# Summing two groups of score products on GpSimd, and an earlier place for three loads, in a decoder layer

## The diff under test

A new GpSimd function `sum_keys` adds up the products of the two groups that were multiplied ahead, in place, by halving: 16 + 16 of a head's 32 products, then 8 + 8, 4 + 4, 2 + 2, and a last addition that writes the logits. VectorE's `key_sums` returns after the two products for these groups, for every tile but the first. `sum_keys` for the next tile is called behind the gathers of each tile and ahead of `x2_rstd_of`. The `shift` waits for it. On SyncE, the loads of the own rows of tile 1 and of x1 of tiles 2 and 3 are issued ahead of the four loads of MLP weights and no longer behind them.

```diff
@@ sync
                     if d == 15:
                         sp.wait_ge(misc_ready, START + misc_number(B, "share", 14, False, True) + 1)
                         load_res(0, 0)
+                        load_x1(0, 2)
+                        load_x1(0, 3)
+                        load_own(0, 1)
                         for dst, part in zip(w1_sb, parts):
...
-                    if d == 18:
-                        load_own(0, 1)
-                        load_x1(0, 2)
-                        load_x1(0, 3)
@@ key_sums (VectorE)
+                    if groups == tuple(range(KEYS_AHEAD)) and n:
+                        for g in groups:
+                            multiply(g)
+                        return
                     multiply(groups[0])
@@ shift (VectorE)
-                    dve.wait_ge(k_sum, START + n * (NG + 1) + NG + 1)
+                    dve.wait_ge(k_sum, START + (n + 1) * (NG + 1) - KEYS_AHEAD * n)
+                    if n:
+                        dve.wait_ge(k_ahead, START + n)
@@ gpsimd
+                def sum_keys(b, lt):
+
+                    n = b * TT + lt
+                    pool.wait_ge(k_mul, START + n * (NG + 1) + KEYS_AHEAD)
+                    s = slot(lt, 0)
+                    kk = nb[:, s:s + KEYS_AHEAD, :, 0:D].rearrange("p s n (h d) -> p (s n) h d", h=H)
+                    width = DH // 2
+                    while width > 1:
+                        pool.tensor_tensor(kk[:, :, :, 0:width], kk[:, :, :, 0:width], kk[:, :, :, width:2 * width], ALU.add)\
+                            .then_inc(k_half, 1)
+                        level = DH.bit_length() - 1 - width.bit_length()
+                        pool.wait_ge(k_half, START + (n - 1) * (DH.bit_length() - 2) + level + 1)
+                        width //= 2
+                    pool.tensor_tensor(logits[:, lt % 2, 0:KEYS_AHEAD * GN, :], kk[:, :, :, 0], kk[:, :, :, 1], ALU.add)\
+                        .then_inc(k_ahead, 1)
@@ attention (GpSimd)
                             if k == 1:
                                 weight_values(b, lt, POOL_V_GROUPS[-1:])
+                        if more or lt < TT - 1:
+                            sum_keys(*next_tile(b, lt))
                         if lt % RT == 0 and not early:
                             y_rstds(b - 1, half_)
                         x2_rstd_of(b, lt)
@@ cross_late (GpSimd)
                     if d == 18:
                         for i in range(NG + AHEAD + 4, 2 * NG + AHEAD):
                             gather(0, i)
+                        sum_keys(0, 1)
```

More of the change, by code:

```diff
@@ L403, in decoder_layer @@
             k_mul, k_sum = sem("k_mul"), sem("k_sum")
+            k_half, k_ahead = sem("k_half"), sem("k_ahead")
             max_step, shifted, exp_done = sem("max_step"), sem("shifted"), sem("exp_done")
```

## The computation

```python
Q = heads(query, Wq); K = heads(key, Wk); V = heads(value, Wv)
...
nk = flatK[:, :, idx_table]          # 12 rows for each of 512 queries
nv = flatV[:, :, idx_table]
self_logits = jnp.einsum('bhnd,bhnd->bhn', Q, K) * scale
nbr_logits = jnp.einsum('bhld,bhlnd->bhln', Q, nk) * scale
nbr_logits = jnp.where(causal_mask[None, None], -jnp.inf, nbr_logits)
all_logits = jnp.concatenate([self_logits[..., None], nbr_logits], axis=-1)
w = jax.nn.softmax(all_logits, axis=-1)
all_v = jnp.concatenate([V[:, :, :, None, :], nv], axis=3)
out = jnp.einsum('bhln,bhlnd->bhld', w, all_v)
```

## Where the time went without the edit

| what | before |
|---|---|
| median of 3 runs | 2299.0 us (2291.67 to 2299.38) |
| the profiled execution: its own time, its span | 2284.85 us, 2283.0 us |
| TensorE, VectorE, ScalarE, GpSimd busy, share of the span | 87%, 81%, 46%, 49% |
| mean granted TensorE clock | 0.952 of full speed |
| VectorE busy from 2200 to 2284 us | 1.74 us |
| VectorE's first key product of tile 2 | at 1143.30 us |
| VectorE's wait for gathered rows at L1439, 1500 to 2200 us | 59.5 us in 49 waits |

### One profiled run, no edit

The page is one execution under the profiler, slowest core; times in us unless marked ns, Lnnn a source line. Parts: engine busy times, 40 slices in busy tenths (PEclk is TensorE's granted clock), DMA queues, the critical chain, the costliest instruction groups (busy, mean ns, idle before and its releaser), DMA issues.

```text
span 2283.0 us, 34454 instructions
## 1 busy us (share of the span) xinstructions
PE 1982.2 (87%) x11744; PEld 1042.2 (46%) x11744; DVE 1852.2 (81%) x2416; ACT 1057.4 (46%) x1854; POOL 1127.2 (49%) x1132
## 2 busy tenths in 40 slices
PE   5699999999999999877249998999899899989997
PEld 2244444344444444322025555555555555555655
DVE  7579888889898898878688888888888888888940
ACT  3255555555555555544114444444444444444443
POOL 3325555545364555362554554645645546546520
PEclk9799999999999999989579999999999999999999
DMA  5344343435444443434855756656667567566520
GB/s 185 112 125 130 121 141 117 155 123 158 130 130 157 128 134 128 146 126 150 298 189 208 247 187 230 225 201 239 207 209 257 186 212 242 193 238 226 194 75 19
DMA packets 188809, 392.51 MB, mean 172 GB/s; under 512 B 20692, under 2 KB 82260, under 8 KB 188632
## 3 DMA queue, kind: packets, MB, share of 16 engines
q1 hardware_dynamic: 133336, 188.91, 25.6%
q0 software_dynamic: 55296, 201.35, 25.4%
HBM read 312.33 MB, written 77.59 MB: 171 GB/s over the span
## 4 chain that ended last, share of the span: by engine, by line
DVE 28%; PE 12%; DMA 7%; POOL 6%; issue 5%; SPq 2%; ACT 1%; DVEq 0%; POOLq 0%; ACTq 0%
DVE e_ps L1501 7%; DVE swapped L1448 5%; DMA inputs<-kv_flat,idx_rows 5%; DVE inputs L1439 5%; DVE inputs L1497 4%; PE aux L900 3%; POOL inputs L1696 3%; POOL inputs L1724 2%; PE misc_ps L924 2%; PE o_ps L924 2%; PE rows_ps L860 1%; PE e_ps L860 1%; POOL tree L1622 1%; SPq L575 1%; DMA nodes<-kv_flat 1%
## 5 line engine op out<-in xcount | busy, mean ns | idle before, releaser
L1696 POOL DMA_INDIRECT inputs<-kv_flat,idx_rows x384 | 373.4, 972 | 136.2 <-issue 91.4
L1375 DVE TENSOR_REDUCE neg_max<-rows_ps 128x1 f32<-128x512 f32 x512 | 326.7, 680 | 88.7 <-PE rows_ps L784 85.6
L729 PE MATMUL aux<-inputs 128*128 128x512 f16 x1536 | 358.3, 386 | 32.1 <-POOL inputs L1607 21.5
L900 PE MATMUL aux<-probs,queries 128*128 128x256 f16 x2048 | 357.4, 277 | 0.7 <-issue 0.7
L1724 POOL TENSOR_TENSOR inputs<-inputs,split_up 128x1024 f32<-128x1024 f32 x96 | 182.6, 1916 | 245.0 <-DVE split_up L1485 244.3
L1501 DVE TENSOR_TENSOR e_ps<-e_ps,inputs 128x512 f32<-128x512 f32 x384 | 268.3, 699 | 42.6 <-POOL inputs L1724 20.8
L1102 ACT ACTIVATE probs<-e_ps 128x1024 f32<-128x1024 f32 x256 | 261.9, 1023 | 77.3 <-PE e_ps L816 75.1
L900 PE MATMUL aux<-probs,keys 128*128 128x256 f16 x1024 | 282.5, 276 | 0.0
L729 PEld LDWEIGHTS aux<-inputs 128*128 128x128 f16 x1536 | 151.0, 99 | 218.4 <-POOL inputs L1607 21.5
L1416 DVE TENSOR_TENSOR probs<-probs 128x2048 f32<-128x2048 f32 x96 | 230.4, 2400 | 16.8 <-ACT probs L1102 16.7
L1448 DVE TENSOR_REDUCE swapped<-inputs 128x32 f32<-128x1024 f32 x192 | 229.7, 1212 | 0.0
(11 more groups left out here) (164 smaller groups left out, 3427.3 us busy)
## 6 DMA issues: line engine op xcount, KB each, us to landing
kv_flat<-nodes SPq DMA_DIRECT2D x128, 256.0 KB
nodes<-kv_flat SPq DMA_DIRECT2D x32, 512.0 KB
queries<-qk_dram SPq DMA_DIRECT2D x96, 128.0 KB, 2.7
keys<-qk_dram SPq DMA_DIRECT2D x96, 128.0 KB, 3.0
split_up<-in_pieces SPq DMA_DIRECT2D x40, 256.0 KB
inputs<-in_xT SPq DMA_DIRECT2D x8, 1024.0 KB, 6.3
inputs<-in_ctxT SPq DMA_DIRECT2D x8, 1024.0 KB, 7.6
qk_dram<-high SPq DMA_DIRECT2D x32, 256.0 KB, 2.2
```

The lines of the kernel that those rows point to most:

```text
L729: mm = pe.matmul(o[:], w_part[:, w, c, f], x_part[:, which, c, :], start=c + k == 0, stop=c == KC - 1 and k == 2)
L900: mm = pe.matmul(HB[c % 2][:, 0:RW], w[:, k, c * P:(c + 1) * P], x_part[:, k, half * RW:(half + 1) * RW], start=k + i == 0, stop=k == KC - ...
L1375: dve.tensor_reduce(neg_max[:, g % 2, at + i:at + i + 1], rows_ps[:, i, :], AX.X, ALU.max, negate=True).then_inc(max_done, 1)
L1696: pool.indirect_dma_start(nb[:, slot(lt, g), k, :], None, rows, bass.IndirectOffsetOnAxis(idx_rows[:, lt, at:at + 1], 0))\
```

## A guess before measuring

The prediction took VectorE's largely serial loop to set the pace. From 2299 us it took 34 for the tiles and 16 for the loads, giving 2249, raised to 2252 us for DMA traffic; range 2234 to 2282.

## Timing with the edit

The edit saved 3.2% of the run time.

The changed kernel takes 2220.1 us (median of 4 runs, 2217.18 to 2225.76) against 2295.3 us for the kernel before in the same comparison. The ratio is 0.9683, with a 95% interval of 0.9659 to 0.9707: about 73 us less (75 us between the medians).

The account below looks back on a forecast made before the run.

Parts of the forecast that it names:

- The loop as the pace-setter: Cross-attention and MLP half: VectorE's largely serial loop sets the pace, about 35 us per tile, with 2.3 us of reductions inside.
- TensorE's waits will keep about half: Per tile: TensorE, 92% busy, has 2.9 us to give, but its waits leave a saving of 1.1 us, 34 us over 31 tiles.
- The additions hide, barely: GpSimd's five additions behind the last gather: about 4.2 us, fitting in 4.9 us of idle time per tile.
- The load order gives 16 us: Once, at the first tiles: loads ahead of the MLP weights shorten two VectorE waits, 16 us in all.
- The first wait: VectorE waits 11.6 us for tile 1's own rows, queued behind the MLP weights; it should vanish.
- The second: VectorE waits 8.5 us for tile 2's query projection, whose x1 was queued behind the MLP weights; it should mostly vanish.
- traffic that meets the weights: Copies and gathers meet the weight loads on the DMA engines, so 2252 us was taken instead of 2249.

Follow-up runs that it names:

- the kernel with VectorE 92% busy: The kernel after without GpSimd's sums, both reductions on VectorE and moved behind the additions of the values: 2219.2 us, ratio 0.9638.

## Afterwards

### Why the gain was larger than forecast

**The main cause.** VectorE's two reductions of the groups multiplied ahead stood between a tile's shift and its normalisation. Everything between the shift and the additions of the values delays the point at which slots of the ring come free, and with it the gathers for the next tile, on which the next tile's shift hangs. Taking the two reductions (2.3 us) out of that stretch shortened every tile from 34.82 to 32.60 us, nearly one for one. Moving them on VectorE itself to behind the additions of the values, with no help from GpSimd, gave the same (2219.2 us against 2220.1; 0.9638 and 0.9683 of the kernel before). Moving only one gave half (2252.8 us, 33.60 us per tile).

The chain of waits of the kernel after, behind the values of one tile, shows the link (start us, us, what):

```profile
1610.55 0.71 DVE e_ps L1507
1611.26 0.26 issue
1611.52 0.52 POOL inputs L1702
1612.04 0.43 issue
1612.47 1.10 POOL inputs L1730
1613.57 0.98 issue
1614.56 0.98 POOL inputs L1702
1615.54 0.30 issue
1615.84 0.07 POOL inputs L1702
1615.92 1.17 issue
1617.09 0.94 POOL inputs L1702
1618.02 0.30 issue
1618.33 6.77 DMA inputs<-kv_flat,idx_rows
1625.09 0.02 issue
1625.12 1.22 DVE inputs L1439
```

VectorE's additions (L1507) free a slot, GpSimd issues the gathers (L1702) one behind the other with a value product (L1730) between them, a gather lands 6.8 us later, and only then VectorE multiplies it (L1439). While this runs, VectorE has more time than work: it waits 3.2 us per tile for gathered rows.

**The loop as the pace-setter: right.** The prediction said that VectorE's serial loop sets the pace and that the two reductions lie in it. The runs show both: the place of the two reductions moved the pace by 2.2 us, and their amount did not.

**"TensorE's waits will keep about half": wrong, and this is the step that failed.** The prediction took 2.3 us per tile out of the loop, but because TensorE was busy 92% it let TensorE's waits keep half, and set 1.1 us per tile (34 us in all). The pace moved by 2.2 us. With GpSimd's sums and the old load order the kernel took 2234.7 us against 2299.2, 65 us less between the medians and 71 by the ratio of 0.9692, which is 2.1 to 2.3 us for each of 31 tiles. With extra matmuls that raised TensorE's work to the 31.9 us per tile of the kernel before, and 97.8% busy, the pace stayed at 32.65 us. So TensorE's waits kept nothing that shows. Its 8% of idle time were room for 2.9 us per tile, and the loop took 2.2 of them.

**"The additions hide, barely": right, with the price too low.** The estimate was 4.2 us and they took 5.09. VectorE waited for them 5.0 us in 600 us of the trace, under 0.3 us per tile, and the kernel without any sum was not faster (2224.7 us). The price was carried over from GpSimd's additions in the tree: from 1,024 and 512 elements, (2028 - 1064) / 512 = 1.88 ns per element and 0.10 us per instruction. Halving the 512-element addition on gives 4.0 us, and with this fixed part 4.2. The new additions, in place on parts of each head, took (2382 - 1279) / 512 = 2.15 ns per element and 0.18 us per instruction, five times. Why they cost more than the tree's is not shown. The tree's own additions of 256, 128 and 64 elements took 0.86, 1.24 and 1.07 us in the kernel before and did not halve, so that the estimate came as near as it did is partly luck. The Trainium skill, page GPSIMD Engine Reference, section "3.1 Elementwise — side-by-side cycle accounting", gives about 2.6 cycles per element for an addition of two inputs; at 1.2 GHz that is an estimate of 2.17 ns. The new additions agree with it at 2.15 ns, the tree's at 1.88 ns are below it.

**"The load order gives 16 us": wrong.** With only the three loads moved, the kernel took 2300.8 us against 2299.2 (ratio 1.0004, 0.9982 to 1.0026), no gain; on top of the sums the new order gave between nothing and some 10 us. The first wait of 11.6 us did vanish. The second, for tile 2's query, was put down to its x1 load. In the kernel before, TensorE's transposes of that x1 (L875) ran at 1128.8 us, ahead of the copy at 1137.4 us on which the projection waited. After the change they ran at 1111.1 us, and the wait grew all the same, from 8.5 to 11.5 us. ScalarE copies this query only behind the x1 pieces of the last batch, and these wait for a store, in both kernels. The store took 2.8 us in the kernel before and 6.2 after, where it started 12.2 us behind the last weight load and no longer 24.7.

**The two errors** are opposite. Of the measured 73 us, nothing to 10 are the loads' and 63 to 73 the tiles', so the tiles were taken 29 to 39 us too low and the loads 6 to 16 us too high; 3 us of the gain had been given up for traffic that meets the weights. The direction was right and the size short by 26 us. It is luck that the errors partly cancel.

**VectorE and GpSimd side by side: no cost.** VectorE's product with the query takes 1.216 us after and 1.217 before, though GpSimd's busy time went from 327 to 440 us of 600. One at 1625.12 us, in the middle of GpSimd's additions (1624.26 to 1629.28 us), took 1.22 us. The Trainium skill, page GPSIMD Engine Reference, section "1. Specifications", says that GpSimd's SBUF interface is contended by VectorE instructions with two SBUF inputs or in a two-port mode. The products and the additions of the values read one input from PSUM; for them the trace agrees with it.

### What to carry to other kernels

Before work is handed to another engine, look whether its own engine waits a little later in the same round. Here 2.3 us of reductions cost 2.2 us per tile between the softmax's shift and the freeing of the gather buffers, and nothing a few microseconds further on, where VectorE waits for rows anyway; the move alone gave all the gain.

An engine's busy share says how much room it has, not how much of a gain it will keep. The Trainium skill, page Perfetto Trace Analysis, section "Identifying the Most-Contended Engine", advises to find the bottleneck engine by occupancy, and for TensorE to go by the work it does against its peak and by the busy share of its weight loads (here 56%), not of its matmuls. That points to VectorE at 86%. The engine is the right one, since its loop sets the pace, but not through its amount of work: the kernel with VectorE 92% busy was as fast as the one with 85%. The Trainium skill, page Perfetto Trace Analysis, section "Optimization Strategy", says to find the gaps on that engine and what ends them; here they are the gaps ahead of the key products, 51.6 of 600 us in the kernel before, and gathers end them.

A load that ends a wait earlier is worth only what the next wait leaves: follow the order of every engine up to the next meeting point.

### What the runs showed of the hardware beyond that

Over 1500 to 2100 us TensorE's mean granted clock was 0.97 in the kernel before (busy 549.3 of 600 us), 0.98 with one reduction moved (556.6 us) and 1.00 after (566.2 us), full speed being the 2.4 GHz level. TensorE's busy time per tile fell by 1.1 us with it (31.9 to 30.8), which was not needed: the extra matmuls put it back and the pace stayed.

Doing the same self-attention half, the profiled executions reached tile 0's shift at times from 1079.9 to 1098.3 us. That scatter of 18 us is as large as the effect forecast for the loads, and only counting from that shift made the two parts of the change comparable in single traces.
